# A graph-attention block on eight cores: another order of each engine's work within a batch

**Profile.** How to read it: one execution, slowest core, us unless ns; L and a number is a source line. 1 busy time by engine, 2 the same in 40 slices (tenths; PEclk the granted TensorE clock), 3 DMA queues, 4 the chain that set the end, 5 groups by cost and what they waited for, 6 DMA issues and landing times.

```text
span 409.9 us, 8942 instructions; the slowest of 8 cores (407.1 to 409.9 us)
## 1 busy us (share of the span) xinstructions
PE 365.1 (89%) x3519; PEld 293.8 (72%) x3519; DVE 323.0 (79%) x696; ACT 316.4 (77%) x548; POOL 291.5 (71%) x251
## 2 busy tenths in 40 slices
PE   7569787989899898989989898989989898998995
PEld 2238566867788686867868687777868686886894
DVE  3997697969888796969878796988879697977601
ACT  1683969788787988888798878878898888868722
POOL 1842497959688696959878695978869695974621
PEclk9698899999999999999999999999999999999999
DMA  5320010202011020201111030201001010101011
GB/s 130 133 79 0 1 53 2 102 2 86 20 54 51 32 74 1 104 2 54 53 51 54 2 104 0 69 38 53 1 14 40 2 52 2 53 3 51 2 53 53
DMA packets 5370, 17.68 MB, mean 43 GB/s; under 512 B 592, under 2 KB 1104, under 8 KB 5328
## 3 DMA queue, kind: packets, MB, share of 16 engines
q1 hardware_dynamic: 5184, 16.91, 11.7%
q10 hardware_dynamic: 144, 0.20, 0.3%
HBM read 8.72 MB, written 8.39 MB: 42 GB/s over the span
## 4 chain that ended last, share of the span: by engine, by line
DVE 45%; ACT 23%; PE 17%; issue 8%; POOL 3%; DMA 2%; ACTq 0%; DVEq 0%; POOLq 0%
DVE energy L551 23%; ACT prob L806 8%; DVE prob_pair L598 6%; ACT wide L806 5%; ACT prob_pair L818 5%; PE bank_a L411 5%; PE zpsums L353 4%; ACT zt L854 4%; PE energy L321 4%; DVE stat L540 4%; DMA x_sb<-in_x 2%; DVE q_mov L623 2%; DVE q_sta L628 2%; DVE ut_lo L602 2%; DVE nbias_up L556 2%
## 5 line engine op out<-in xcount | busy, mean ns | idle before, releaser
L551 DVE TENSOR_SCALAR_CACHE_REDUCE energy<-energy,nbeta 128x1024 f32<-128x1024 f32 x126 | 161.5, 1284 | 45.4 <-PE energy L321 45.3
L353 PE MATMUL zpsums<-ut,prob 128*128 128x129 f32 x1016 | 142.1, 282 | 0.9 <-POOL ut L996 0.9
L353 PEld LDWEIGHTS zpsums<-ut,prob 128*128 128x128 f32 x1016 | 125.0, 193 | 1.2 <-POOL ut L996 1.1
L1006 POOL TENSOR_TENSOR prob_pair<-wide,prob_pair 128x1024 bf16<-128x1024 f32 x45 | 95.9, 2131 | 2.0 <-ACT prob_pair L818 1.9
L806 ACT ACTIVATE prob<-energy,nbias 128x1024 f32<-128x1024 f32 x63 | 70.2, 1115 | 25.3 <-DVE energy L551 23.7
L349 PE MATMUL zpsums<-ut_hi,prob_pair 128*128 128x129 f16 x476 | 87.7, 222 | 0.7 <-DVE ut_lo L602 0.6
L806 ACT ACTIVATE wide<-energy,nbias_up 128x1024 f32<-128x1024 f32 x60 | 66.8, 1113 | 27.9 <-DVE nbias_up L556 27.9
L351 PE MATMUL zpsums<-ut_hi,prob_pair 128*128 128x129 f16 x476 | 87.8, 220 | 0.0
L350 PE MATMUL zpsums<-ut_lo,prob_pair 128*128 128x129 bf16 x476 | 87.7, 219 | 0.0
L321 PE MATMUL energy<-q_mov,q_sta 128*128 128x512 f16 x252 | 75.3, 381 | 3.5 <-ACT wide L806 1.5
L977 POOL TENSOR_TENSOR hid_lo<-hid,hid_hi 128x512 f16<-128x512 f32 x30 | 34.1, 1157 | 54.4 <-ACT hid_hi L812 54.4
(11 more groups left out here) (159 smaller groups left out, 610.1 us busy)
## 6 DMA issues: line engine op xcount, KB each, us to landing
x_sb<-in_x SPq DMA_DIRECT2D x15, 512.0 KB, 3.4
out_y<-xhy SPq DMA_DIRECT2D x15, 512.0 KB, 2.7
x_sb<-in_x SPq DMA_DIRECT2D x2, 256.0 KB, 5.6
out_y<-xhy SPq DMA_DIRECT2D x1, 256.0 KB, 3.0
out_y<-xhy SPq DMA_DIRECT2D x2, 128.0 KB, 1.9
first_sb<-in_first ACTq DMA_DIRECT2D x1, 192.0 KB, 5.7
more_sb<-in_more SPq DMA_DIRECT2D x1, 131.5 KB, 5.1
```

The costliest lines, as they stand in the source:

```text
L353: mm = pe.matmul(z, prob_f32(b, n)[:, cols], ut[:, b % 2, n, :], start=(n == 0), stop=(n == T - 1))
L551: lowest = dve.tensor_scalar(e_block(b, k)[:, :], e_block(b, k)[:, :], nbeta[:, :], None, ALU.mult, ALU.min, accum_out=nbias[:, k:k + 1])
L1006: pool.tensor_tensor(prob_lo(b, n), wide[:, n, :], prob_hi(b, n), ALU.subtract).then_inc(pool_lo_done, 1)
```

**Timings so far.**

| what | value |
|---|---|
| time, median of 3 runs | 410.96 us (410.85 to 411.42) |
| profiled execution | 411.66 us, span of its slowest core 409.9 us |
| spans of the 8 cores | 407.1 to 409.9 us |
| busy TensorE matmul / weight load | 365.1 us (89%) / 293.8 us (72%) |
| busy VectorE / ScalarE / GpSimd | 323.0 us (79%) / 316.4 us (77%) / 291.5 us (71%) |
| chain that ended last | VectorE 45%, ScalarE 23%, TensorE 17%, issue 8%, GpSimd 3%, DMA 2% |

**Reference program.**

```python
h = relu(layernorm(x))                      # over the 1024 positions
q = wq @ h                                  # 32 x 1024
energy = q.T @ q                            # 1024 x 1024
attn = softmax(energy, axis=-1)
attn = attn / (1e-9 + attn.sum(axis=1))     # columns
v = adj @ h + bv
r = v @ attn                                # 128 x 1024
t = batchnorm(adj @ (h - r) + bt)           # a scale and a bias for each channel
y = x + h + relu(t)
```

**Patch.** The loop over c = 2 to 15 is written out for each engine, with the same operations in another order. TensorE: `transform(c-2, 1)` moves from behind block 0 of `attend` to behind the fourth energy block, `project_q(c+1, 1)` from behind the fourth to behind the sixth, `transform(c-1, 0)` from behind the sixth to behind the eighth, and two `attend` blocks stand between the second and third energy blocks. VectorE: `low_prob(c, 0)` moves from behind the third `row_max` to behind the eighth, the layer norm's `stats` from behind the seventh to behind the second, the second `split_q` behind the sixth, and `invert_colsum` ahead of what stood before it. ScalarE: the float16 copy of the hidden tile stands ahead of the first `softmax`, and `scale_z` moves ahead of the float16 copies of the probabilities. GpSimd: `add_hidden` and `layer_norm` stand earlier, the second `finish` last. No operation is added or taken away, and no buffer changes.

```diff
--- before.py
+++ after.py
@@ -490,24 +490,30 @@
                     transform(0, 0)
 
             for c in range(2, B):
-                for k in range(T):
-                    energies(c, k)
-                    if k:
-                        attend(c - 1, k - 1)
-                    else:
-                        attend(c - 2, T - 1)
-                    if k == 1:
-                        transform(c - 2, 1)
-                    elif k == 2 and has(c + 1):
-                        project_q(c + 1, 0)
-                    elif k == 3 and has(c + 1):
-                        project_q(c + 1, 1)
-                    elif k == 4:
-                        project_u(c, 0)
-                    elif k == 5:
-                        transform(c - 1, 0)
-                    elif k == 6:
-                        project_u(c, 1)
+                energies(c, 0)
+                attend(c - 2, T - 1)
+                energies(c, 1)
+                attend(c - 1, 0)
+                attend(c - 1, 1)
+                energies(c, 2)
+                if has(c + 1):
+                    project_q(c + 1, 0)
+                energies(c, 3)
+                transform(c - 2, 1)
+                attend(c - 1, 2)
+                energies(c, 4)
+                attend(c - 1, 3)
+                project_u(c, 0)
+                energies(c, 5)
+                if has(c + 1):
+                    project_q(c + 1, 1)
+                attend(c - 1, 4)
+                energies(c, 6)
+                attend(c - 1, 5)
+                energies(c, 7)
+                transform(c - 1, 0)
+                project_u(c, 1)
+                attend(c - 1, 6)
 
 
             attend(LAST - 1, T - 1)
@@ -538,6 +544,12 @@
             def stats(b, g):
 
                 dve.bn_stats(stat[:, g, :], x_sb[:, b % SLOTS, halves(g)]).then_inc(stat_step, 1)
+
+            def both_stats(b):
+                dve.wait_ge(stats_done, b)
+                dve.wait_ge(x_in[b % SLOTS], 16 * (b // SLOTS + 1))
+                for g in range(2):
+                    stats(b, g)
 
             def aggregate(b):
                 dve.wait_ge(stat_step, 2 * b + 2)
@@ -746,30 +758,32 @@
                     add_c(1, 1)
 
             for c in range(2, B):
-                for k in range(T):
-                    if k == 1:
-                        invert_colsum(c - 2, T - 2)
-                    elif k in (3, 5, 7):
-                        invert_colsum(c - 1, k - 3)
-                    if k == 0:
-                        invert_rowsum(c - 1, 1)
-                        low_ut(c - 1)
-                    row_max(c, k)
-                    if k == 2:
-                        low_prob(c, 0)
-                    elif k in (3, 4) and has(c + 1):
-                        split_q(c + 1, k - 3)
-                    elif k == 5:
-                        add_c(c, 0)
-                        invert_rowsum(c, 0)
-                    elif k == 6 and has(c + 2):
-                        dve.wait_ge(x_in[(c + 2) % SLOTS], 16 * ((c + 2) // SLOTS + 1))
-                        for g in range(2):
-                            stats(c + 2, g)
-                    elif k == 7:
-                        if has(c + 2):
-                            aggregate(c + 2)
-                        add_c(c, 1)
+                invert_rowsum(c - 1, 1)
+                low_ut(c - 1)
+                row_max(c, 0)
+                row_max(c, 1)
+                invert_colsum(c - 2, T - 2)
+                if has(c + 2):
+                    both_stats(c + 2)
+                row_max(c, 2)
+                row_max(c, 3)
+                invert_colsum(c - 1, 0)
+                if has(c + 1):
+                    split_q(c + 1, 0)
+                row_max(c, 4)
+                invert_rowsum(c, 0)
+                if has(c + 2):
+                    aggregate(c + 2)
+                invert_colsum(c - 1, 2)
+                add_c(c, 0)
+                row_max(c, 5)
+                if has(c + 1):
+                    split_q(c + 1, 1)
+                row_max(c, 6)
+                invert_colsum(c - 1, 4)
+                row_max(c, 7)
+                low_prob(c, 0)
+                add_c(c, 1)
 
 
             invert_rowsum(LAST, 1)
@@ -897,30 +911,33 @@
             high_ut(1)
 
             act.wait_ge(setup_dve, DVE_DONE)
+            relu(0, 0)
             for c in range(2, B):
-                for k in range(T):
-                    if k == 1:
-                        scale_z(c - 2, T - 2)
-                    elif k in (3, 5, 7):
-                        scale_z(c - 1, k - 3)
-                    if k == 0:
-                        if c == 2:
-                            relu(0, 0)
-                        if has(c + 1):
-                            hidden_f32(c + 1)
-                    elif k == 1 and has(c + 1):
-                        hidden_high(c + 1)
-                    elif k == 2:
-                        relu(c - 2, 1)
-                    elif k in (3, 4) and has(c + 1):
-                        high_q(c + 1, k - 3)
-                    elif k == 6:
-                        relu(c - 1, 0)
-                    elif k == 7:
-                        high_ut(c)
-                    softmax(c, k)
-                    if k in (0, 2, 4):
-                        high_prob(c, (0, 1, 3)[k // 2])
+                if has(c + 1):
+                    hidden_f32(c + 1)
+                    hidden_high(c + 1)
+                softmax(c, 0)
+                softmax(c, 1)
+                scale_z(c - 2, T - 2)
+                high_prob(c, 0)
+                if has(c + 1):
+                    high_q(c + 1, 0)
+                softmax(c, 2)
+                high_prob(c, 1)
+                softmax(c, 3)
+                relu(c - 2, 1)
+                scale_z(c - 1, 0)
+                softmax(c, 4)
+                if has(c + 1):
+                    high_q(c + 1, 1)
+                high_prob(c, 3)
+                softmax(c, 5)
+                scale_z(c - 1, 2)
+                softmax(c, 6)
+                high_ut(c)
+                softmax(c, 7)
+                scale_z(c - 1, 4)
+                relu(c - 1, 0)
 
 
             scale_z(LAST - 1, T - 2)
@@ -1054,19 +1071,18 @@
 
             for c in range(2, B):
                 scale_u(c - 1, 1)
-                finish(c - 2, 0)
                 if has(c + 1):
                     low_hidden(c + 1)
-                finish(c - 2, 1)
+                    add_hidden(c + 1)
+                finish(c - 2, 0)
+                high_prob(c, 2)
                 low_prob(c, 1)
-                high_prob(c, 2)
-                if has(c + 1):
-                    add_hidden(c + 1)
-                low_prob(c, 2)
-                scale_u(c, 0)
-                low_prob(c, 3)
                 if has(c + 2):
                     layer_norm(c + 2)
+                scale_u(c, 0)
+                low_prob(c, 2)
+                low_prob(c, 3)
+                finish(c - 2, 1)
 
             scale_u(LAST, 1)
             finish(LAST - 1, 0)
```

**Predicted.** The prediction took a ring of engines, none full, stalled by order, with TensorE's 21.7 us a batch as the floor. At 22.3 us, 1.2 us less in each of 14 batches, 411 - 17 = 394 us, range 385 to 404.

**Outcome.** Change in run time: -7.3%.

The changed kernel takes 381.28 us (median of 4 runs, 380.87 to 382.25) against 411.19 us: a ratio of 0.927, 95% interval 0.925 to 0.930, 29.9 us less. The prediction said 394 us, 385 to 404: the direction was right, the size too small. Each time in this document is the median of the runs in the faster of the chip's two states; two runs in which the cores of one die showed a lower granted clock (445.53 and 420.33 us) are left out.

What follows compares the result with a forecast made beforehand.

Steps and rivals of the forecast that it cites:

- 22.3 us a batch: Batch time in the loop after the change: 1.2 us less in each of 14 batches, 17 us in all.
- The allowance: TensorE and VectorE in the loop: both nearly dense at 21.7 to 22.9 us a batch, taken as 22.3.
- its one stated cost: VectorE's low part, 1.85 us, after the eighth row minimum pushes the next batch's first row minimum back about 1.2 us.
- The floor: TensorE in the loop: if every stall went, it would leave about 21.7 us a batch, at its full clock.
- The stalls: Loop waits: VectorE for energies, 2.9 us a batch, and TensorE for zt, 1.6 us; both should mostly go.
- the second transform does the same ahead of the seventh block: Ahead of the seventh energy block: softmax, float16 copy, zt scalings and transposes follow one another; no separate size given.
- The moved transform: TensorE's list in the loop: each transform moves behind an energy block that does not need it; no separate size given.
- The opposite case: Stalls move to another shared-bank semaphore; pushed low part adds 1.2 us in 14 batches, about 428 us; slower 0.10.

**Why the prediction had the direction and not the size.**

**The cause of the outcome.** TensorE no longer waits for zt, the attended columns after their scaling on ScalarE. In the kernel before, a batch took 23.48 us. In it TensorE stood still for 1.80 us ahead of the third energy block, between the products of a transform and the transposes that read zt, which came late; ahead of the seventh block the same stall was only 0.22 us. In the changed kernel the transposes follow the products at once, a batch takes 21.33 us, and TensorE is busy for 289.67 of 290 us of the loop. The two stalls are 2.02 of the 2.15 us saved in a batch, and 14 batches times 2.15 us are 30.1 us, against 29.9 us measured. With one product of each transform left out, about 6.0 us of TensorE's work in the loop, the changed kernel took 375.7 us instead of 381.3: TensorE's work now sets the time.

**The step that failed: 22.3 us a batch, where 21.33 us were measured.** The prediction added an allowance for stalls that stay to TensorE's busy time, 21.7 us. Both terms were too large, the allowance by 0.6 us and the busy time by 0.37 us; over 14 batches that is 13.6 us, about the 12.7 us by which 394 us was too much.

**The allowance.** The prediction's range of 21.7 to 22.9 us is as wide as its one stated cost: the low part of a block of probabilities (`low_prob(c, 0)`), moved to the end of VectorE's batch, was to push the next batch's first row minimum back by 1.2 us. In the changed kernel that row minimum does begin late, 0.9 us after its energies are there. It costs nothing, because TensorE has the second energy block and three attend blocks to do before it needs the softmax behind that row minimum, and reaches that point some 1.5 us after the softmax is done. More than half of the gain even hangs on the late place: with the low part alone put back behind the third row minimum, the changed kernel took 397.4 us, 16.1 us more. There it delays the split of q, which frees the bank that the next projection waits for, 1.0 us in each batch.

**The floor.** The limit was named rightly and put too high: the work that took 21.7 us of busy time took 21.33 us without stalls. Matmul ends are modelled in the profile: a product of a transform is booked with 0.38 us, but the next one starts 0.22 us after it. Ahead of a stall nothing follows, so some 0.16 us of each of the two stalls were booked as busy time.

**The stalls: the main one right, the other taken for too much.** The prediction read zt behind a float16 copy and a transform ahead of an energy block as the stall, and said that "the second transform does the same ahead of the seventh block". The first held; the second stall was 0.22 us. With zt ahead of the copies and the hidden copy ahead of the first softmax, and nothing else changed, the old kernel fell to 393.9 us, 18 of the 30 us: the stall ahead of the third block shrank by 1.09 us and the step by 1.38 us.

**The moved transform: right, and for a second reason too.** The prediction wanted the transform away from zt. The change makes this zt ahead of one copy, but behind the second softmax, with its column sum behind the second row minimum instead of ahead of it, so zt is not early in itself; with the transform behind the fourth energy block it is early enough all the same. Putting the copy back ahead of zt left 381.7 us, no difference that the runs resolve. So a later transform takes away all of the stall, in whichever order ScalarE works, and an earlier zt alone took away 1.09 of its 1.80 us. The prediction did not see that the transform also serves as fill. Put back ahead of the third energy block, with zt made one softmax earlier, it cost 8.3 us with its ReLU left late and 10.3 us with its ReLU early, although TensorE's matmuls waited for zt only once. From the third energy block through row minimum and softmax to the fifth takes 3.36 us, and without the transform TensorE runs out of work in that gap, some 0.4 us in each batch.

**The opposite case.** The prediction's way to a slower kernel was that stalls move to the shared banks. They do, when the lists do not agree: with TensorE's new list alone the kernel took 469.5 us, with the three other new lists alone 490.2 us (there the loop also ran at a mean granted clock of 0.95, so not all of it is waiting). So the parts do not add up: 18 us for an earlier zt alone, 16 us for the place of the low part, 8 us for a transform's place, 58 and 79 us lost for half the change.

**Left open.** What the transform's place is worth in the old kernel was not settled. The run that moved it there (415.9 us) took away TensorE's wait for zt, but put a GpSimd addition beside a VectorE operation that then took 1.70 us instead of 0.67, and TensorE waited for that and for softmaxes instead. The hidden copy, the second q projection, the second transform and the layer norm's place were not tried one by one.

**What to carry to other kernels.**

Where several engines work through fixed lists, look for the gap between an instruction and the next of its kind that depends on it through the other engines (here 3.36 us from one energy block to the next but one), and see that the busiest engine has that much other work in its list between them. To size what a new order can give, add up the gaps between the starts of the busiest engine's instructions, stall by stall: here one place in the batch held 1.80 of 2.15 us. Move an operation in the lists of all engines that share its buffers, since a list that fits the old places of its partners can cost more than the whole change brings. An operation whose consumer's engine has other work queued ahead can be late at no cost, while the same operation ahead of one that frees a shared buffer held TensorE up for 1.0 us in each batch.

**What the runs showed of the hardware.**

A VectorE operation that reads two tiles from SBUF took longer when a GpSimd operation that reads SBUF had begun before it, and the profile books the wait as busy time, not as idle time. The same low part of the probabilities took 1.93 us on average in the loop of the kernel before and 1.22 us in the one with zt alone made earlier. In the kernel before, the second of two GpSimd operations, together from 207.80 to 210.08, was under way when it began:

```profile
207.80 2.28 POOL L977 TENSOR_TENSOR hid_lo<-hid,hid_hi 128x512 f16<-128x512 f32 x2 [3.44 <-ACT hid_hi L812]
...
209.23 1.93 DVE L598 TENSOR_TENSOR prob_pair<-wide,prob_pair 128x1024 bf16<-128x1024 f32 x1
```

With zt earlier, GpSimd began 0.15 us after VectorE, and it was the GpSimd addition that took 2.20 us, where the same addition five microseconds earlier took 1.27:

```profile
218.31 1.27 POOL L1014 TENSOR_TENSOR xhy<-xhy,act_t 128x512 f32<-128x512 f32 x1
...
223.36 1.22 DVE L598 TENSOR_TENSOR prob_pair<-wide,prob_pair 128x1024 bf16<-128x1024 f32 x1
223.51 2.20 POOL L1014 TENSOR_TENSOR xhy<-xhy,act_t 128x512 f32<-128x512 f32 x1 [1.70 <-ACT act_t L844]
```

The low part of u shows the same: 0.67 us in the kernel before, and 1.70 us in the run that moved a transform in the old kernel, where a GpSimd addition had begun 0.13 us ahead of it. The Trainium skill (SBUF — State Buffer, section "Who interferes with whom") says that a VectorE instruction with two SBUF inputs contends with a GpSimd instruction that reads SBUF. The same section of the Trainium skill says that the order of issue decides which of the two is blocked. The trace agrees with both: 1.93 and 1.70 us where GpSimd came first, 1.22 and 0.67 us where VectorE did.

In one run the granted clock fell after TensorE had stalled. With the three other new lists alone, TensorE was busy for 7.51 of the 12 us from 240 to 252 us at a granted clock of 1.00, and in the next 8 us the granted clock was 0.79, a mix of the 2.4 and the 1.2 GHz level; in the loop as a whole it was 0.95, where the changed kernel shows 1.00. That the stalls are the cause was not tested.
